# An LSTM step by step on one core: f, g and i in PSUM banks of their own, i last and without a sum on VectorE

### Which function is being tuned?

```python
def step(carry, xw_t):                 # 1024 steps, batch 2, D = H = 256
    prev_h, prev_c = carry
    a = xw_t + prev_h @ Wh             # xw_t = x_t @ Wx + b, 4 x 256 gate values
    i = sigmoid(a[:, :H]); f = sigmoid(a[:, H:2*H])
    o = sigmoid(a[:, 2*H:3*H]); g = tanh(a[:, 3*H:])
    next_c = f * prev_c + i * g
    next_h = o * tanh(next_c)
    return (next_h, next_c), next_h
out = x + hs                           # starts from h0 = cond_1024, c0 = 0
```

### What does the change do?

f and g each get a bank with three columns side by side (the three input parts land there in one matmul), i gets a bank in which it is accumulated in place like o. The copy of g goes; g is written twice by the tanh instead. In the step, g's matmuls come before i's, and ScalarE reads i straight from its bank. The carry and the tanh of i count on one semaphore (`cell_in_done`), the opened o and the tanh of the cell on another (`h_in_done`). The input parts are cut in halves of 8 steps into a ring of 16 steps instead of a buffer for all steps.

```diff
             def step(r, u, inputs):
...
                 pe.wait_ge(f_sum_done, t + 1)
-                put_f(r_next, u_next, True)
+                put_beside(f_ps, F, u_next, True)
...
-                pe.wait_ge(gi_sum_done, t + 1)
-                put_gi(r_next, u_next, True)
+                pe.wait_ge(g_sum_done, t + 1)
+                put_beside(g_ps, G, u_next, True)
+                pe.wait_ge(cell_in_done, 2 * (t + 1))
+                put_one(i_ps, I, u_next, True)
                 pe.wait_ge(tanh_o_done, t + 1)
-                put_o(r_next, u_next, True)
+                put_one(o_ps, O, u_next, True)
                 pe.wait_ge(h_hi_done, t + 1)
-                low_weights(F)
-                low_weights(G)
-                low_weights(I, range(1))
+                low_weights(f_ps, F)
+                low_weights(g_ps, G)
+                one_part(i_ps, w_hi, I, 0, halves=range(1))
                 pe.wait_ge(h_lo_done, t + 1)
-                high_weights(F).then_inc(f_done, 1)
-                low_weights(I, range(1, M))
-                high_weights(G)
-                high_weights(I).then_inc(gi_done, 1)
-                o_weights().then_inc(o_done, 1)
+                both_parts(f_ps, F).then_inc(f_done, 1)
+                both_parts(g_ps, G).then_inc(g_done, 1)
+                one_part(i_ps, w_hi, I, 0, halves=range(1, M))
+                one_part(i_ps, w_lo, I, 0)
+                one_part(i_ps, w_hi, I, 1, True).then_inc(i_done, 1)
+                one_part(o_ps, w_hi, O, 0)
+                one_part(o_ps, w_lo, O, 0)
+                one_part(o_ps, w_hi, O, 1, True).then_inc(o_done, 1)
...
-                act.wait_ge(gi_sum_done, t + 1)
-                act.activation(scan_gig.rearrange("p (m b) e -> p m b e", b=B),
-                               gi_sum.rearrange("p m j b -> p m b j"), ACT.Tanh, scale=unscale_reg)\
-                   .then_inc(tanh_gi_done, 1)
+                act.wait_ge(g_sum_done, t + 1)
+                act.activation(scan_g, g_sum[:].unsqueeze(2).to_broadcast(scan_g.shape), ACT.Tanh, scale=unscale_reg)\
+                   .then_inc(tanh_g_done, 1)
+                act.wait_ge(i_done, t + 1)
+                act.activation(scan_i, i_ps.rearrange("p m j b -> p (m j b)"), ACT.Tanh, scale=unscale_reg)\
+                   .then_inc(cell_in_done, 1)
...
             def new_cell(t):
 
-                dve.wait_ge(tanh_gi_done, t + 1)
-                dve.wait_ge(carry_done, t + 1)
+
+                dve.wait_ge(cell_in_done, 2 * (t + 1))
                 dve.tensor_tensor_scan(scan_out, scan_by, scan_plus, 0.0, ALU.mult, ALU.add).then_inc(c_done, 1)
...
             def h_high(t):
-                dve.wait_ge(tanh_c_done, t + 1)
-                dve.wait_ge(o_gate_done, t + 1)
+                dve.wait_ge(h_in_done, 2 * (t + 1))
                 dve.tensor_tensor(h_parts[:, :, 0], o_gate[:], tanh_c.rearrange("p (m b) -> p m b", b=B),
                                   ALU.mult).then_inc(h_hi_done, 1)
...
-                    if cut_next and u % 2 and u // 2 < len(CUTS):
-                        CUTS[u // 2](r + 1)
+                    if u < len(CUTS):
+                        CUTS[u](r, 1)
+                    if cut_next and HALF <= u < HALF + len(CUTS):
+                        CUTS[u - HALF](r + 1, 0)
```

More of the change, by code:

```diff
@@ L16 @@
 U = 16
+HALF = U // 2
 AHEAD = 2
@@ L21 @@
 O, F, G, I = range(4)
-G_AGAIN = 4
-SLOTS = 5
+SLOTS = 4
 H_BITS = 14
@@ L64, in lstm_residual @@
         unscale = sb("unscale", [P, 1])
-        xw_sb = sb("xw_sb", [P, R, M, SLOTS, U, X_PARTS, B], BF16)
-        xw_whole = sb("xw_whole", [P, C, U, B])
-        xw_left = sb("xw_left", [P, C, U, B])
+        xw_sb = sb("xw_sb", [P, M, 2, SLOTS, HALF, X_PARTS, B], BF16)
+        xw_whole = sb("xw_whole", [P, R, 2, C, HALF, B])
+        xw_left = sb("xw_left", [P, C, HALF, B])
         ident = sb("ident", [P, P], BF16)
@@ L73, in lstm_residual @@
         tanh_o = sb("tanh_o", [P, M, B])
+        g_sum = sb("g_sum", [P, N])
         o_gate = sb("o_gate", [P, M, B])
@@ L81, in lstm_residual @@
         f_bank = bank("f_ps")
-        gi_bank = bank("gi_ps")
+        g_bank = bank("g_ps")
+        i_bank = bank("i_ps")
         o_bank = bank("o_ps")
         f_sum_bank = bank("f_sum_ps")
-        gi_sum_bank = bank("gi_sum_ps")
         c_bank = bank("c_ps")
@@ L88, in lstm_residual @@
         xw_ps = bank("xw_ps")
-        f_ps = f_bank[:, 0:M * 2 * B].rearrange("p (m j s b) -> p m j s b", m=M, j=1, s=2)
-        gi_ps = gi_bank[:, 0:M * 3 * 2 * B].rearrange("p (m j s b) -> p m j s b", m=M, j=3, s=2)
-        o_ps = o_bank[:, 0:M * B].rearrange("p (m j b) -> p m j b", m=M, j=1)
+        f_ps, g_ps = (a[:, 0:M * X_PARTS * B].rearrange("p (m s b) -> p m s b", m=M, s=X_PARTS)
+                      for a in (f_bank, g_bank))
+        i_ps, o_ps = (a[:, 0:M * B].rearrange("p (m j b) -> p m j b", m=M, j=1) for a in (i_bank, o_bank))
         f_sum = f_sum_bank[:, 0:N]
-        gi_sum = gi_sum_bank[:, 0:N * 3].rearrange("p (m j b) -> p m j b", m=M, j=3)
         scan_out = c_bank[:, 0:N * 3]
@@ L101, in lstm_residual @@
         scan_plus = scan_flat[:, 1::2]
-        scan_gig = scan_in[:].rearrange("p n e s -> p n (e s)")[:, :, 1:4]
+        scan_g = scan_in[:].rearrange("p n e s -> p n (e s)")[:, :, 1:4:2]
+        scan_i = scan_flat[:, 2::6]
         scan_carry = scan_flat[:, 5::6]
@@ L127, in lstm_residual @@
         xw_part1_done = sem("xw_part1_done")
-        xw_part2_done = sem("xw_part2_done")
         xw_cut = sem("xw_cut")
         f_done = sem("f_done")
-        gi_done = sem("gi_done")
+        g_done = sem("g_done")
+        i_done = sem("i_done")
         o_done = sem("o_done")
         f_sum_done = sem("f_sum_done")
-        gi_sum_done = sem("gi_sum_done")
+        g_sum_done = sem("g_sum_done")
         tanh_f_done = sem("tanh_f_done")
-        tanh_gi_done = sem("tanh_gi_done")
+        tanh_g_done = sem("tanh_g_done")
+        cell_in_done = sem("cell_in_done")
         tanh_o_done = sem("tanh_o_done")
-        carry_done = sem("carry_done")
         c_done = sem("c_done")
         c_half_done = sem("c_half_done")
-        o_gate_done = sem("o_gate_done")
-        tanh_c_done = sem("tanh_c_done")
+        h_in_done = sem("h_in_done")
         h_hi_done = sem("h_hi_done")
@@ L182, in w_tile, with put_beside @@
             return w[:, k, at:at + P]
[L184 to L190, removed]
         @block.tensor
         def _(pe):
[L194 to L209, removed]
+            def put_beside(ps, g, u, start):
+                return pe.matmul(ps.rearrange("p m s b -> p m (s b)"), ident[:],
+                                 xw_sb[:, :, u // HALF, g, u % HALF].rearrange("p m s b -> p m (s b)"),
+                                 start=start, stop=not start, skip_group_check=True)
@@ L210, in put_o, with put_one, low_weights @@
+            def put_one(ps, g, u, start):
                 for part in range(X_PARTS):
-                    mm = pe.matmul(o_ps, ident[:], xw_sb[:, r, :, O:O + 1, u, part], start=(start and part == 0),
+                    mm = pe.matmul(ps, ident[:], xw_sb[:, :, u // HALF, g:g + 1, u % HALF, part], start=(start and part == 0),
                                    stop=(not start and part == X_PARTS - 1), skip_group_check=True)
                 return mm
-            def low_weights(g, halves=range(M)):
+            def low_weights(ps, g):
+                for k in range(M):
+                    for m in range(M):
+                        pe.matmul(ps[:, m, 0], w_tile(w_lo, m, g, k), h_parts[:, k, 0],
+                                  start=False, stop=False, skip_group_check=True)
@@ L216, in low_weights, with both_parts, one_part @@
+            def both_parts(ps, g):
+                for k in range(M):
+                    for m in range(M):
+                        mm = pe.matmul(ps[:, m, 0:2].rearrange("p s b -> p (s b)"), w_tile(w_hi, m, g, k),
+                                       h_parts[:, k].rearrange("p s b -> p (s b)"),
+                                       start=False, stop=(k == M - 1), skip_group_check=True)
+                return mm
+            def one_part(ps, w, g, part, stop=False, halves=range(M)):
                 for k in halves:
@@ L217, in low_weights @@
                     for m in range(M):
[L218 to L236, removed]
+                        mm = pe.matmul(ps[:, m, 0], w_tile(w, m, g, k), h_parts[:, k, part],
+                                       start=False, stop=(stop and k == M - 1), skip_group_check=True)
@@ L246, in step @@
                 t = r * U + u
-                r_next, u_next = r + (u + 1) // U, (u + 1) % U
-                if u == U - 1:
-                    pe.wait_ge(xw_cut, r + 2)
+                u_next = (u + 1) % U
+                if u_next % HALF == 0:
+                    pe.wait_ge(xw_cut, 2 * r + u // HALF + 2)
                 pe.wait_ge(f_sum_done, t + 1)
-                put_f(r_next, u_next, True)
```

(78 more changed lines are left out.)

### What did one profiled run look like?

One profiled execution on the slowest core, in us unless ns is written; L12 is line 12 of the kernel. 1 busy time (PEld: TensorE's weight loads), 2 busy tenths in 40 slices (PEclk: granted clock), 3 DMA queues, 4 the chain that ended last, 5 costly groups with the idle time before them and its releaser, 6 DMA issues.

```text
span 2000.3 us, 119054 instructions
## 1 busy us (share of the span) xinstructions
PE 1962.6 (98%) x46044; PEld 1854.6 (93%) x46044; DVE 1369.5 (68%) x9747; ACT 617.5 (31%) x4099; POOL 5.1 (0%) x8
## 2 busy tenths in 40 slices
PE   7999999999999999999999999999999999999997
PEld 7999999999999999999999999999999999999986
DVE  5666666666666666666666666666666666666666
ACT  2333333333333333333333333333333333333332
POOL 1000000000000000000000000000000000000000
DMA  2000000000000000000000000000000000000000
GB/s 86 0 0 0 0 0 0 0 0 0 0 0 0 0 0 0 0 0 0 0 21 0 0 0 0 0 0 0 0 0 10 0 0 0 0 0 0 0 10 5
DMA packets 1719, 6.63 MB, mean 3 GB/s; under 512 B 416, under 2 KB 672, under 8 KB 1568
## 3 DMA queue, kind: packets, MB, share of 16 engines
q1 hardware_dynamic: 1696, 6.30, 0.8%
HBM read 4.20 MB, written 2.10 MB: 3 GB/s over the span
## 4 chain that ended last, share of the span: by engine, by line
PE 96%; issue 1%; DVE 1%; ACT 1%; POOLq 0%; DMA 0%; SPq 0%; POOL 0%; DVEq 0%
PE xw_ps L241 24%; PE o_ps L235 16%; PE f_ps L219 13%; PE gi_ps L227 11%; PE gi_ps L219 11%; PE o_ps L211 9%; PE f_ps L227 6%; PE f_ps L200 3%; PE f_ps L197 2%; PE gi_ps L197 1%; PE gi_ps L200 1%; POOLq L43 0%; DMA wh_sb<-w_h 0%; DVE c_ps L450 0%; DVE gi_sum_ps L436 0%
## 5 line engine op out<-in xcount | busy, mean ns | idle before, releaser
L241 PE MATMUL xw_ps<-x_sb,wx_sb 128*128 (+1 forms) x2016 | 618.9, 402 | 11.4 <-DVE wx_sb L338 6.7
L241 PEld LDWEIGHTS xw_ps<-x_sb,wx_sb 128*128 128x128 f32 x2016 | 520.8, 320 | 17.8 <-DVE wx_sb L338 6.7
L317 ACT ACTIVATE tanh_f<-f_sum_ps 128x4 f32<-128x4 f32 x1024 | 177.4, 173 | 1076.6 <-DVE f_sum_ps L431 1076.6
L219 PE MATMUL gi_ps<-h_parts,w_lo 128*128 128x4 f16 x8184 | 469.2, 166 | 0.0
L219 PEld LDWEIGHTS gi_ps<-h_parts,w_lo 128*128 128x128 f16 x8184 | 376.4, 104 | 0.0
L227 PE MATMUL gi_ps<-h_parts,w_hi 128*128 128x8 f16 x8184 | 360.8, 167 | 0.0
L235 PE MATMUL o_ps<-h_parts,w_hi 128*128 128x2 f16 x8184 | 359.8, 165 | 0.0
L211 PE MATMUL o_ps<-xw_sb,ident 128*128 (+1 forms) x3072 | 338.3, 177 | 2.5
L431 DVE TENSOR_REDUCE f_sum_ps<-f_ps 128x4 f32<-128x8 f32 x1024 | 178.6, 174 | 204.2 <-PE f_ps L227 180.6
L227 PEld LDWEIGHTS gi_ps<-h_parts,w_hi 128*128 128x128 f16 x8184 | 297.4, 104 | 0.0
L235 PEld LDWEIGHTS o_ps<-h_parts,w_hi 128*128 128x128 f16 x8184 | 297.4, 104 | 0.0
(11 more groups left out here) (57 smaller groups left out, 2658.4 us busy)
## 6 DMA issues: line engine op xcount, KB each, us to landing
x_sb<-x_p SPq DMA_DIRECT2D x1, 1984.0 KB, 11.1
wx_sb<-w_x SPq DMA_DIRECT2D x1, 1024.0 KB, 4.9
wh_sb<-w_h SPq DMA_DIRECT2D x1, 1024.0 KB, 6.7
out_p<-out_sb SPq DMA_DIRECT2D x1, 1020.0 KB, 4.0
out_p<-out_sb SPq DMA_DIRECT2D x1, 512.0 KB, 2.7
out_p<-out_sb SPq DMA_DIRECT2D x1, 448.0 KB, 2.5
out_p<-out_sb SPq DMA_DIRECT2D x1, 68.0 KB, 1.6
x_sb<-x_p SPq DMA_DIRECT2D x1, 64.0 KB, 4.7
```

Source lines behind the costliest of these rows:

```text
L219: pe.matmul(out, w_tile(w_lo, m, g, k), h_parts[:, k, 0:1].to_broadcast(out.shape), start=False, stop=False, skip_group_check=True)
L241: return pe.matmul(xw_ps[:, chunk * n * B:(chunk + 1) * n * B], w_tile(wx_sb, m, g, k), x_sb[:, ts, k, :], start=(k == 0), stop=(k == KD - 1))
L317: act.activation(tanh_f[:], f_sum, ACT.Tanh, scale=unscale_reg).then_inc(tanh_f_done, 1)
```

### How long did it take before?

| what | value |
|---|---|
| time, median of 3 (range) | 2002.45 us (2002.26 to 2003.11) |
| profiled execution: its time, its span | 2002.13 us, 2000.3 us |
| busy: PE, DVE, ACT | 1962.6 us (98%), 1369.5 us (68%), 617.5 us (31%) |
| PE matmuls in all | 46044 |
| one step, between the first weight loads of two steps (1000.93, 1002.84) | 1.91 us |
| input product, mean of one matmul (L241, 2016 of them) | 402 ns |
| sum of f (L431), sum of g and i (L436) | 174 ns, 191 ns |
| tanh of f (L317), of g and i (L319), of the cell (L327) | 173, 183, 158 ns |
| scan (L450), product for h (L462) | 192, 158 ns |

### What did the forecast say?

The recurrence bounds the kernel, at 1.91 us a step. Dropping the sum over i gains 0.09 us, gate o gives most back; 0.03 us over 1023 steps is 30 us, so 1973 us, 1958 to 2002 in 8 of 10 cases.

### What happened to the run time?

Change in run time: +16.9%.

The changed kernel takes 2341.07 us (median of 4 runs, 2339.86 to 2344.85) against 2002.61 us: ratio 1.169, 95% interval 1.1676 to 1.1704. It is slower by 338 us, where about 30 us less was forecast.

The account below looks back on a forecast made before the run.

Parts of the forecast that it names:

- the sum itself: Whole-kernel gain reckoned as 0.03 us a step over 1023 steps, 30 us, giving 1973 us.
- the five more matmuls a step: In TensorE's stream: five added matmuls, 0.13 us a step, with room of 0.09 us or, thought likelier, about 0.17 us.
- The way to slower that it named: TensorE's stream: if only 0.09 us is free, a step grows by 0.04 us to 2045 us; slower 0.15.
- the gate o becomes the end of the recurrence: Step's end: o's matmuls end 0.107 us later, product for h at 1002.61 instead of 1002.63, most gain given back.
- the sum over i: VectorE's 0.19 us sum before i's tanh; removing it starts the scan at 1002.13 instead of 1002.22, worth 0.09 us a step.

### Why was the prediction wrong?

**The main cause.** The change made TensorE's loop longer, 1639 instructions in place of 1573, because g and i no longer share matmuls and i takes three matmuls for its input. At its place in the program its code then no longer stays with the engine from one turn to the next, and at each of its 61 jumps back TensorE waits until the code is fetched again. With nothing altered but 64 more instructions ahead of that loop (the product of the first state with its weights, done twice), the time fell from 2341.07 to 1979.81 us and the packets of code that the profile counts from 567 to 19. That is 361 us, or about 6 us a jump with the 4 us that the added work costs. And the kernel before, its loop unchanged, went from 2003 to 2179 us when 16 instructions were put ahead of it. That the loop's place in the program decides is shown. That its length counts by way of the number of blocks of 256 instructions (one packet each) that it covers is inferred, and the kernel before with 32 instructions ahead of its loop, 1998 us without fetches, does not fit the plainest form of it.

**The step that failed** is the sum itself: it took the time as the length of a step times 1023, and put the jump from one group of 16 steps to the next at nothing. Its 61 jumps cost about 365 us, 6 us each. It counted the five more matmuls a step as time in TensorE's stream (0.13 us), and not as code, 160 more loads and matmuls in the loop's body, less the address instructions that the ring saved. The way to slower that it named, a stream that no longer fits into the step and 2045 us, did not come about: inside the loop, away from the jumps, the changed kernel starts the first matmuls on the state for f at 1046.12 and 1048.01, a step of 1.89 us against 1.91 before.

**That the gate o becomes the end of the recurrence held.** The forecast was that without the sum over i the cell would be ready earlier, and that each step would then wait for o. One step of the changed kernel with the 64 instructions ahead, from the timeline of VectorE and ScalarE:

```profile
1000.68 0.19 DVE L437 TENSOR_TENSOR_SCAN c_ps<-scan_in 128x12 f32<-128x12 f32 x1
1000.75 0.17 ACT L312 ACTIVATE tanh_o<-o_ps 128x4 f32<-128x4 f32 x1
...
1000.90 0.16 ACT L316 ACTIVATE tanh_c_ps<-c_ps 128x4 f32<-128x4 f32 x1
1000.96 0.17 DVE L441 TENSOR_SCALAR o_gate<-tanh_o 128x4 f32<-128x4 f32 x1
...
1001.16 0.16 DVE L448 TENSOR_TENSOR h_parts<-o_gate,tanh_c_ps 128x4 f16<-128x4 f32 x1
```

The tanh of the cell ends at 1001.06, the opened gate at 1001.13, and the product for h starts at 1001.16: o comes last, where before it was the cell's tanh, and 0.07 us of the gain is lost in waiting for o. It is so in nearly all steps. The waits of the product for h for the cell's tanh (us in total, times, longest) are, with 64 instructions ahead, in the kernel before and in the changed one:

```profile
DVE h_parts L462 <- ACT tanh_c_ps L327: 161.7, 1024, 0.5
...
DVE h_parts L448 <- ACT tanh_c_ps L316: 9.8, 62, 0.2
```

**The size of the gain came close, once the fetches are gone.** With the same 64 instructions put ahead of both loops the spans are 1978.0 and 2005.5 us, 27.5 us or 0.027 us a step; 0.03 us a step was forecast. In part that is luck: the forecast's own times, the product for h at about 1002.61 instead of 1002.63, give 0.02 us, about 20 us in all. And the kernel before with 32 instructions ahead moved by 4 us for no known reason, so the 27.5 us is not surer than that. The forecast was short of one term of about 365 us.

**Reading it from the profile before.** The trace of the kernel before shows 17 packets of instructions for a loop that runs 62 times, so its code was kept; how near the limit it was does not show in that number. The Trainium skill, page "Runtime: NRT & Kernel Launch", section "Instruction fetch mechanics", gives TensorE 128 KiB for 2048 instructions, refilled in blocks of 256, and warns that a jump to code that isn't there stops the engine until it is fetched. The runs agree with the block (packets of 16384 bytes) and with the stop (4.46 us at the loop's first matmul). The same section also speaks of only two blocks held; the measurements decide against that for TensorE, as a loop of 1573 instructions jumped back 61 times without a packet.

### What carries over to other kernels?

When a change alters how many instructions a long loop holds, count them: here a loop of TensorE of 1573 or 1639 instructions (6.1 or 6.4 times 256) was near the limit, and its place in the program decided, so code ahead of it matters as well. After a run, look at the queue of instructions first: packets that grow with the number of jumps (567 instead of 17), and "issue" waits at the loop's first instruction, were here the sign that code is fetched again. Then shift or shorten the loop before the change inside it is judged; here a gain of 27 us lay under a loss of about 365 us.

### What did the runs show of the hardware?

- A jump back in TensorE's loop was free of fetches or cost nine packets of 16384 bytes and about 6 us. In the kernel before, 16 instructions more ahead of the loop brought such jumps (2179 us in place of 2003), and with 32 more there were none again (1998 us).
- The fetch stops the engine twice: 4.1 us on average at the target of the jump (250.6 us at 61 jumps of the changed kernel), and 1.7 us (104.6 us at the same jumps) a little further on, at the same instruction of the program in both kernels that stop, 42 instructions behind the loop's first in the changed kernel and 28 in the kernel before with 16 more ahead. Later in the loop no stop shows.
- Near the limit the jumps behave differently within one execution: with 16 instructions more ahead of the loop of the kernel before, 27 of 61 stopped, and of all the jumps only these had packets that began beside them.
